# The third attention: one score block per batch, maxima added as columns, turned probabilities; gates with 128 rows

## What was changed

The scores are made once per batch, as before with queries on partitions, from features times wc plus wa (bias), against features. Two thin products give, for each token, the columns wb, wa and wa - wb. VectorE takes the row maximum, turns it into a column correction on a bf16 diagonal, and a product with a matrix of ones adds it to every column of the same PSUM block; the block then serves as turned (its matrix is symmetric but for the row and column terms), and the exponential takes the row term as bias and writes the turned probabilities at once. Attending uses those as weights with 65 columns, the division happens on the 64 attended features, and these are turned into partitions 64 to 127 of one tile, with the features in 0 to 63. The gates are then one f32 product with 128 rows and one bf16 product for the bias, which GpSimd splits beforehand into three bf16 parts. The fillers of steps 2 and 3 go.

```diff
-        "selection": 11, "c_norm": 34, "c_steps": {1: 1, 2: 3, 3: 3}, "a_steps": {3: 4},
+        "selection": 11, "c_norm": 34, "c_steps": {1: 1}, "a_steps": {3: 4},
...
-WA, WA_W = columns(("w1", E2 * F2), ("wr", E2), ("b2", E2), ("y3", C1), ("gx", 3 * C), ("ga", 3 * C),
+WA, WA_W = columns(("w1", E2 * F2), ("wr", E2), ("b2", E2), ("wc", 1), ("rows", 3),
                    ("gate", E3), ("fb2", E3))
+GT3, GT3_W = columns(("both", 3 * C), ("bias", 3 * C), ("own", 3))
...
@@ sync
             sp.dma_start(WAs[:, :], wa).then_inc(sem("wa_landed"), 16)
+            sp.dma_start(WGs[:, :], wg).then_inc(sem("wg_landed"), 16)
...
@@ gpsimd, ahead of x3b
+            pool.wait_ge(sem("wg_landed"), 16)
+            pool.wait_ge(sem("wa_landed"), 16)
+            rows = WAs[0:C, WA["rows"]]
+            pool.tensor_tensor(rows[:, 2:3], rows[:, 1:2], rows[:, 0:1], ALU.subtract).then_inc(sem("gate_prep"), 1)
...
+            pool.tensor_tensor(gate_bias[0:3, :], gb_own[:, 0, :], gb_own[:, 2, :], ALU.add) \
+                .then_inc(sem("gate_prep"), 1)
...
@@ tensor
-            def middle_c(b):
+            def scores_c(b):
...
                 pe.wait_ge(sem("c_xf"), b + 1)
+                if b == 0:
+                    pe.wait_ge(sem("gate_prep"), 11)
+                for q in range(TB):
+                    last = pe.matmul(bank[b % 2][:, N + 3 * q:N + 3 * q + 3], XAc[0:C, b * N + q * P:b * N + q * P + P],
+                                     WAs[0:C, WA["rows"]], start=True, stop=True)
+                last.then_inc(sem("c_rows_p"), 1)
                 if b >= 2:
-                    pe.wait_ge(sem("c_lhs"), b - 1)
-                pe.matmul(bank[2 + b % 2][0:C1, 0:N], WAs[:, WA["y3"]], XF["c"][:, b * N:b * N + N],
-                          start=True, stop=True).then_inc(sem("c_lhs_p"), 1)
+                    pe.wait_ge(sem("c_exp"), 2 * (b - 1))
+                for q in range(TB):
+                    last = pe.matmul(bank[4 + b % 2][:, q * N:q * N + N], LHSc[0:C, b * N + q * P:b * N + q * P + P],
+                                     XAc[0:C, b * N:b * N + N], start=(q == 0), stop=False, skip_group_check=True)
+                last.then_inc(sem("c_s"), 1)
...
+            def columns_c(b):
+                pe.wait_ge(sem("c_diag"), 2 * b + 2)
+                for q in range(TB):
+                    last = pe.matmul(bank[4 + b % 2][:, q * N:q * N + N], onesb[:, :], diagc[:, b, :],
+                                     start=False, stop=(q == TB - 1), skip_group_check=True)
+                last.then_inc(sem("c_col"), 1)
+            def attend_c(b):
+                pe.wait_ge(sem("c_exp"), 2 * b + 2)
+                if b >= 2:
+                    pe.wait_ge(sem("c_an"), b - 1)
+                for q in range(TB):
+                    for k in range(TB):
+                        last = pe.matmul(bank[2 + b % 2][:, q * C1:q * C1 + C1], S_PT[:, b, k, q * P:q * P + P],
+                                         XN["c"][:, TB * b + k, :], start=(k == 0), stop=(k == TB - 1))
+                last.then_inc(sem("c_av"), 1)
+            def turn_c(b):
+                pe.wait_ge(sem("c_an"), b + 1)
...
+                for q in range(TB):
+                    last = pe.transpose(bank[6][:, q * P:q * P + P], ANc[:, TB * b + q, :], ident)
+                last.then_inc(sem("c_ct_p"), 1)
+            def gates_c(b):
+                pe.wait_ge(sem("c_ct"), b + 1)
...
                 for q in range(TB):
                     c = slice(b * N + q * P, b * N + q * P + P)
                     dst = bank[b % 2][:, q * 3 * C:(q + 1) * 3 * C]
-                    pe.matmul(dst, XF["c"][:, c], WAs[:, WA["gx"]], start=True, stop=False)
-                    last = pe.matmul(dst, CTc[:, c], WAs[:, WA["ga"]], start=False, stop=True)
+                    pe.matmul(dst, onesb[:, :], gate_bias[:, :], start=True, stop=False)
+                    last = pe.matmul(dst, XAc[:, c], WGs[:, GT3["both"]], start=False, stop=True)
                 last.then_inc(sem("gates"), 1)
...
-            self_attention_c(LHSc, hand_on_c, WARM["c_steps"], middle_c)
+            for i in range(B + 5):
+                if 0 <= i - 1 < B:
+                    keep_warm(WARM["c_steps"].get(i, 0), bank[7])
+                    scores_c(i - 1)
+                if i < B:
+                    if i >= 2:
+                        pe.wait_ge(sem("c_rows"), i - 1)
+                    features("c", i, i % 2)
+                if 0 <= i - 2 < B:
+                    columns_c(i - 2)
+                if 0 <= i - 3 < B:
+                    attend_c(i - 3)
+                if 0 <= i - 4 < B:
+                    turn_c(i - 4)
+                if 0 <= i - 5:
+                    gates_c(i - 5)
...
@@ scalar
-                        act.activation(XF["c"][0:C, i * N:i * N + N], bank[i % 2][0:C, 0:N], ACT.Copy) \
-                            .then_inc(sem("c_xf"), 1)
-                    if 0 <= i - 1 < B:
-                        b = i - 1
-                        act.wait_ge(sem("c_lhs_p"), b + 1)
-                        act.activation(LHSc[:, b * N:b * N + N], bank[2 + b % 2][0:C1, 0:N], ACT.Copy) \
-                            .then_inc(sem("c_lhs"), 1)
+                        act.activation(LHSc[0:C, c], bank[i % 2][0:C, 0:N], ACT.Identity,
+                                       bias=WAs[0:C, WA["rows"]][:, 0:1], scale=WAs[0:C, WA["wc"]])
+                        act.activation(XAc[0:C, c], bank[i % 2][0:C, 0:N], ACT.Copy).then_inc(sem("c_xf"), 1)
...
-                            act.activation(S_P[:, b, q, :], bank[4 + b % 2][:, q * N:q * N + N], ACT.Exp,
-                                           bias=nm[:, t:t + 1], scale=1.0,
-                                           accum_out=dn[:, t:t + 1]).then_inc(sem("att_exp"), 1)
+                            act.activation(S_PT[:, b, q, :], bank[4 + b % 2][:, q * N:q * N + N], ACT.Exp,
+                                           bias=rowc[:, t, 0:1]).then_inc(sem("c_exp"), 1)
...
@@ vector
             def maxima_c(b):
-                dve.wait_ge(sem("att_s"), b + 1)
                 t = slice(TB * b, TB * b + TB)
+                dve.wait_ge(sem("c_rows_p"), b + 1)
+                dve.tensor_copy(rowc[:, t, :].rearrange("p t k -> p (t k)"), bank[b % 2][:, N:N + 3 * TB]) .then_inc(sem("c_rows"), 1)
+                dve.wait_ge(sem("c_s"), b + 1)
                 rows = bank[4 + b % 2][:, :].rearrange("p (q k) -> p q k", q=TB)
-                dve.tensor_reduce(nmaxc[:, t], rows, AX.X, ALU.max, negate=True).then_inc(sem("att_nm"), 1)
+                then(dve.tensor_reduce(nmaxc[:, t], rows, AX.X, ALU.max, negate=True))
+                dve.wait_ge(sem("c_rows"), b + 1)
+                then(dve.tensor_tensor(nmaxc[:, t], nmaxc[:, t], rowc[:, t, 1], ALU.subtract))
+                then(dve.tensor_tensor(nmdc[:, t], nmaxc[:, t], rowc[:, t, 2], ALU.add))
+                for q in range(TB):
+                    dve.tensor_scalar(diagc[:, b, q * P:q * P + P], identb[:, :], nmdc[:, TB * b + q:TB * b + q + 1],
+                                      None, ALU.mult).then_inc(sem("c_diag"), 1)
+            def attended_c(b):
+                t = slice(TB * b, TB * b + TB)
+                v = bank[2 + b % 2][:, 0:TB * C1].rearrange("p (q c) -> p q c", q=TB)
+                dve.wait_ge(sem("c_av"), b + 1)
+                then(dve.reciprocal(rdenc[:, t], v[:, :, C]))
+                dve.tensor_tensor(ANc[:, t, C:2 * C], v[:, :, 0:C], rdenc[:, t].unsqueeze(2).to_broadcast([P, TB, C]),
+                                  ALU.mult).then_inc(sem("c_an"), 1)
...
-            for i in range(2, B + 5):
-                if i - 2 < B:
-                    maxima_c(i - 2)
+            for i in range(1, B + 4):
+                if i - 1 < B:
+                    maxima_c(i - 1)
                 if 0 <= i - 3 < B:
-                    turned_p_c(i - 3)
-                if i >= 6:
-                    x5_of(i - 6)
-                if i - 2 < B:
...
-                    then(dve.reciprocal(rdenc[:, TB * b:TB * b + TB], denc[:, TB * b:TB * b + TB]))
-                    for q in range(TB):
-                        t = TB * b + q
-                        dve.tensor_scalar(S_P[:, b, q, :], S_P[:, b, q, :], rdenc[:, t:t + 1], None, ALU.mult) \
-                            .then_inc(sem("c_pn"), 1)
+                    attended_c(i - 3)
+                if 0 <= i - 5:
+                    x5_of(i - 5)
```

More of the change, by code:

```diff
@@ L68, with hybrid_kernel @@
 W0, W0_W = columns(("wvT", C1), ("wo", C), ("wqk1", 2 * C), ("wv1", C))
-WA, WA_W = columns(("w1", E2 * F2), ("wr", E2), ("b2", E2), ("y3", C1), ("gx", 3 * C), ("ga", 3 * C),
+WA, WA_W = columns(("w1", E2 * F2), ("wr", E2), ("b2", E2), ("wc", 1), ("rows", 3),
                    ("gate", E3), ("fb2", E3))
-def hybrid_kernel(nc, x, xt, w8, w0, wa, w3, w2a, w2b, cst, bias_q, bias_k, lnw, out):
+GT3, GT3_W = columns(("both", 3 * C), ("bias", 3 * C), ("own", 3))
```

(133 more changed lines are left out.)

## The program it belongs to

```python
wa, wb, wc = att_w[:F], att_w[F:2*F], att_w[2*F:]        # x: normed tokens (4, 256, 64)
a = x @ wa;  b = x @ wb
c = einsum('bif,bjf->bij', x * wc, x)
scores = a[:, :, None] + b[:, None, :] + c
attn = softmax(scores, axis=2) @ x
cat = concatenate([x, attn], -1)
z = tanh(cat @ z_w.T + z_b)
r = sigmoid(cat @ r_w.T + r_b)
f = sigmoid(cat @ f_w.T + f_b)
t = t + r * x + f * z
```

## Baseline

| | before |
|---|---|
| median of 3 runs | 189.95 us (189.64 to 191.49) |
| profiled execution | 190.9 us, span 189.0 us |
| TensorE busy, share of the span | 161.8 us, 86% |
| VectorE | 118.0 us, 62% |
| ScalarE | 69.6 us, 37% |
| GpSimd | 57.6 us, 30% |
| mean granted TensorE clock | 0.922 |
| 120 to 136 us, TensorE busy | 15.44 of 16.00 us |
| 120 to 136 us, VectorE busy | 10.41 us |
| 120 to 136 us, ScalarE busy | 8.93 us |

### Profiler output for the unedited kernel

How to read it: one execution, slowest core, us unless ns; L and a number is a source line. 1 busy time by engine, 2 the same in 40 slices (tenths; PEclk the granted TensorE clock), 3 DMA queues, 4 the chain that set the end, 5 groups by cost and what they waited for, 6 DMA issues and landing times. The chain is left out here.

```text
span 189.0 us, 3182 instructions
## 1 busy us (share of the span) xinstructions
PE 161.8 (86%) x1105; PEld 112.3 (59%) x1105; DVE 118.0 (62%) x371; ACT 69.6 (37%) x182; POOL 57.6 (30%) x93
## 2 busy tenths in 40 slices
PE   7999459789999998998799999898998958999920
PEld 2688249179889895774235544465874535776520
DVE  2157769267778796536444367458575698745474
ACT  2452021114454445532546243575435303552130
POOL 6056094055655763415300017400006030000030
PEclk9999955679999999999669999999999999999985
DMA  6990002855540000272000000000000000000002
GB/s 162 362 345 23 0 0 56 174 128 124 120 128 0 5 2 3 63 222 119 3 0 0 0 0 0 2 3 0 2 0 0 3 0 0 0 0 3 0 0 56
DMA packets 6505, 9.97 MB, mean 53 GB/s; under 512 B 2767, under 2 KB 5016, under 8 KB 6106
## 3 DMA queue, kind: packets, MB, share of 16 engines
q1 hardware_dynamic: 6080, 9.29, 17.3%
q10 hardware_dynamic: 410, 0.48, 1.0%
HBM read 8.46 MB, written 1.31 MB: 52 GB/s over the span
## 5 line engine op out<-in xcount | busy, mean ns | idle before, releaser
L457 PE MATMUL bank<-onesb 128*128 128x512 bf16 x141 | 39.9, 431 | 1.0 <-DVE onesb L1131 1.0
L416 POOL TENSOR_TENSOR half_mem<-identb,nm 128x256 bf16<-128x256 bf16 x32 | 19.5, 614 | 20.5 <-DVE nm L1202 20.2
L457 PEld LDWEIGHTS bank<-onesb 128*128 128x128 bf16 x141 | 14.5, 109 | 17.9 <-issue 5.9
L1202 DVE TENSOR_REDUCE nm<-bank 128x2 bf16<-128x352 f32 x32 | 16.4, 517 | 9.7 <-PE bank L573 9.1
L969 ACT ACTIVATE mid_mem<-mid_mem 128x352 f32<-128x352 f32 x20 | 9.9, 496 | 22.2 <-DVE mid_mem L1213 22.2
L571 PE MATMUL bank<-stack_mem 72*128 72x176 bf16 x64 | 13.2, 249 | 2.0 <-DMA stack_mem<-q_parts 1.7
L591 PE MATMUL bank<-stack_mem 72*128 72x176 bf16 x64 | 14.2, 247 | 0.0
L597 PE MATMUL bank<-half_mem,onesb 128*128 128x176 bf16 x64 | 14.0, 246 | 0.0
L573 PE MATMUL bank<-half_mem,identb 128*128 128x176 bf16 x64 | 13.2, 248 | 0.0
L448 POOL TENSOR_TENSOR mid_mem<-mid_mem,bias_mem 128x256 f32<-128x256 f32 x2 | 1.6, 814 | 28.8 <-DVE mid_mem L1531 28.8
L1213 DVE TENSOR_TENSOR mid_mem<-bank,bias_mem 128x352 f32<-128x352 f32 x20 | 10.2, 513 | 0.1
(11 more groups left out here) (273 smaller groups left out, 363.3 us busy)
## 6 DMA issues: line engine op xcount, KB each, us to landing
bias_mem<-bias_q SPq DMA_DIRECT2D x1, 1408.0 KB, 8.2
bias_mem<-bias_k SPq DMA_DIRECT2D x1, 1408.0 KB, 11.7
stack_mem<-q_parts SPq DMA_DIRECT2D x11, 96.0 KB
mid_mem<-w SPq DMA_DIRECT2D x1, 1024.0 KB, 7.3
stack_mem<-k_parts SPq DMA_DIRECT2D x10, 96.0 KB
mid_mem<-w2b SPq DMA_DIRECT2D x1, 512.0 KB, 8.1
q_parts<-half_mem SPq DMA_DIRECT2D x4, 96.0 KB, 2.9
WAs<-wa SPq DMA_DIRECT2D x1, 382.1 KB
```

What stands on the lines that cost most here:

```text
L416: pool.tensor_tensor(diag1[:, b % 2, h, :].rearrange("p (q k) -> p q k", q=TB), identb[:, :].unsqueeze(1).to_broadcast([P, TB, P]), nm1[:, ...
L457: pe.matmul(idle[:, :].rearrange("p (k q) -> p k q", k=4), onesb[:, :], onesb[:, :].unsqueeze(1).to_broadcast([P, 4, P]), start=True, stop ...
L1202: dve.tensor_reduce(nm1[:, n // NH, n % NH, :], bank[n % 2][:, 0:TB * SPAN].rearrange("p (q k) -> p q k", q=TB), AX.X, ALU.max, negate=Tru ...
```

## Timing with the edit

New time over old: 1.0553, so slower.

The changed kernel takes 200.34 us, median of 10 runs (199.87 to 201.07), against 189.99 us (median of 10): 1.0553 times the time before, 95% interval 1.0513 to 1.0592. It is 10.4 us slower, where 0.5 us faster was forecast, and 200.34 lies outside the range.

A forecast was written before the change was run, and what follows sets the result against it. TensorE was taken to bound the third attention: about 2 us saved over the batches, 3.3 with fillers, mostly becoming waiting. Gates 0.4 us earlier, perhaps 0.1 us for preparation and load, gave 189.5 us, range 187.8 to 191.6.

The forecast's parts named there:

- the six fillers: Third attention, steps 2 and 3: six fillers of 0.22 us go, counted in the 3.3 us gain.
- 2.5 us of idle time: Third attention, first three steps: TensorE idles about 2.5 us, following the waits batch by batch.
- strongest way to the other side: Idle early steps without fillers: half clock for one 4.7 us slice adds 2.3 us, ending at 191.9; slower by over 1%: 0.20.
- The gate preparation on GpSimd: GpSimd's preparation for the gates lies in slack; with the added load perhaps 0.1 us.
- added load: An added 198 KB load, another 116 KB smaller, lies in slack; with the gate preparation perhaps 0.1 us.
- most of the saved work turns into waiting: Third attention: most of TensorE's 3.3 us saving becomes waiting; the third batch's gates end 0.4 us earlier.
- The three-column products: Third attention, each batch: TensorE gains products of three columns, about 0.25 us.
- The wait of the third scores for the first batch's exponentials: Third attention: third batch's scores need the first one's exponentials, about 0.9 us, out of their bank.
- the attending products: Third attention, each batch: attending with 65 columns takes eight passes of about 0.12 us, against 0.86 before.

## Looking back

### Why the prediction was wrong

**The main cause is TensorE's clock.** The change makes TensorE wait in the first three steps of the third attention while ScalarE makes two copies of the turned features (0.70, 0.92 and 0.49 us), and it takes away the six fillers (products that nobody reads) of steps 2 and 3. TensorE was busy 1.42 of 3.00 us at the start of the stage, its granted clock fell from full (2.4 GHz) to half (1.2 GHz) at 123.25 us and stayed there for 23.9 us. The stage took 29.40 us instead of 19.54. With fillers in all three waits (and an addition on GpSimd moved, below) the clock stayed at full speed, the stage took 20.56 us and the kernel 192.5 us; with the addition moved alone it was 29.26 us and 198.4 us. The clock is thus worth 8.7 us in the stage, 7.0 us between these two traced spans, and 5.9 us in the medians: in the trace with fillers 1.0 us went again behind the stage, where the clock was at half for 3.4 us, and 0.7 us ahead of it; and the traced execution with the addition alone was 1.1 us above its own median. A kernel before that only lost the same six fillers took 195.1 us instead of 189.9, with the clock at half for 10 us in that stage: the fall does not need the new form. The Trainium skill, in "TensorE: Matmul & The Clock Gate", section "Part 1: The HAM clock gate", describes a gate that passes all or half of the clock's pulses by how busy the engine has been; these traces agree in the two levels, 1.00 and 0.50.

**The step that failed: the fillers' removal was booked as a gain.** The prediction counted the six fillers, 1.3 us, with the gain, saw 2.5 us of idle time in the same steps, and had the clock's fall as its strongest way to the other side. It was the right rival at the wrong odds and the wrong size: slower by more than 1% had a chance of 0.20, and the fall was priced as one slice of 4.7 us at half clock for 2.3 us, which by its own sum (191.9 us) already lay outside the stated range. It lasted 24 us and cost 8.7 in the stage. Removing the six fillers alone, with nothing else changed, cost 5.1 us: they had held the clock.

**The gate preparation on GpSimd did not lie in slack.** The prediction gave this preparation and an added load 0.1 us together. The preparation's 11 steps run in order ahead of a 1.25 us addition and pushed it by 7 us, into the routing's chain, where a 4 x 8 product on VectorE took 1.75 us instead of 0.16. With the addition put ahead of the preparation the kernel took 198.4 us instead of 200.3; with fillers in one wait the same move gave 1.4 us (198.3 to 196.9). That the preparation ahead of the addition costs this much is shown by the times; the traces show where 0.7 of the 1.9 us lie (1.5 us less from the routing on, 0.8 more at a normalisation beside which the addition then runs), and the rest stays open. What the added load costs was not measured. The Trainium skill, in "SBUF — State Buffer", section "SBUF: two separate sides", calls the port pair of VectorE and GpSimd an exclusive lock, held for a whole instruction, also against a VectorE operation with two inputs in SBUF when the GpSimd operation reads SBUF. The trace fits: that product has two such inputs and ended at 98.06 us, the addition at 98.04.

**That most of the saved work turns into waiting was right, but more so than forecast.** At full clock the new form's stage is 1.0 us longer than the old, where 0.4 us shorter was forecast. Two terms were too small. The three-column products take 0.47 us a batch up to the scores' start, not 0.25: 0.9 us over four batches. And TensorE has more empty time in the first three steps than the 2.5 us forecast: fillers stand in 3.3 us of them, and delay the steps by 0.3 us in all, which leaves 3.0. Each step passes through turn, two copies, three-column products and scores one after the other, so that scores follow scores after 2.92 us where the kernel before took 2.26. The wait of the third scores for the first batch's exponentials, which the prediction also named, is only about 0.15 us of this. With the 0.3 us that the fillers themselves cost, that makes 1.7 us where 1.4 are missing; the rest of the sum was off by little, and the attending products, for one, were sized right (0.93 us a batch against 0.96).

**What stays open.** Why the stretches at half clock last 24, 17 and 10 us, and why the clock fell once more behind the stage in three of the eight traces, after a stretch that is in all eight (TensorE busy about 0.93 of 3.00 us). Where the larger part of the 1.9 us for the moved addition lies. The new form with its waits filled still measured 1.2% above the kernel before; whether another order of ScalarE's work would bring it below was not tried.

### What to carry to other kernels

Before booking removed filler work as a gain, ask what TensorE does in its place: where the new order opens waits in the same steps, size the fall for the whole stage, not for one slice. Work added to an engine with little to do still moves everything behind it in that engine's order; look at where the next large operation lands, and what runs on VectorE then. Filling one wait of three only delayed the fall (from 2.6 to 6.5 us after the stage's start), so fill, or remove, all of them before judging the form.

### What the runs showed of the hardware

- TensorE's granted clock stayed at half through 15 us in which it was busy 15.00 of 15.00 us (132 to 147, changed kernel), and came back in the middle of the attending products, at 147.15. In the kernel before without six fillers it came back after 10.2 us that were equally full. A busy share of 100% in the records did not tell here when the clock would return.
- The same stretch of little work (TensorE busy about 0.93 of 3.00 us, with 2.1 us empty in one piece) was followed by a fall of the clock in three of eight traces and by none in five. A stretch that left the clock alone in one execution is no proof for the next.
- Half clock costs a stage less than double. The stage was 29.3 us long with 23.9 of them at half clock, and 20.6 us at full clock throughout. The 5.4 us at full clock taken off both, 23.9 us stand for about 15, 1.6 times; the waits for ScalarE and VectorE in its first steps do not stretch with TensorE's clock (the two copies took 0.56 and 0.36 us at either).
- Small VectorE operations stretched to GpSimd's end: 0.16 us became 1.75 us beside two GpSimd operations of 0.58 and 1.25 us in a row, so the product waited for the second as well, and 0.52 us beside one of 0.58.
